# Three regrouped lanes with scratch of their own, attention weights turned by VectorE in 32x32 blocks, normalisation and masks on GpSimd, and a new static order

**Trace summary.** The page is one execution under the profiler, slowest core; times in us unless marked ns, Lnnn a source line. Parts: engine busy times, 40 slices in busy tenths (PEclk is TensorE's granted clock), DMA queues, the critical chain, the costliest instruction groups (busy, mean ns, idle before and its releaser), DMA issues.

```text
span 3147.3 us, 59446 instructions
## 1 busy us (share of the span) xinstructions
PE 3047.3 (97%) x23003; PEld 2126.0 (68%) x23034; DVE 2202.2 (70%) x7047; ACT 1670.7 (53%) x3346; POOL 653.2 (21%) x788
## 2 busy tenths in 40 slices
PE   8999999999999999999999999999999999999999
PEld 5676676666667676666767666676666766667776
DVE  3466767767677776767777677776777777676654
ACT  1335546554665646456464655645465465545534
POOL 0011303113131221213122130312313031121312
PEclk9999999999999999999999999999999999999999
DMA  3000000000000000000000000000000000000000
GB/s 127 18 8 15 1 24 1 25 1 5 21 1 24 1 11 14 1 24 1 24 1 11 15 1 24 1 25 1 4 21 1 24 1 8 1 5 5 2 8 5
DMA packets 28761, 40.48 MB, mean 13 GB/s; under 512 B 1344, under 2 KB 17728, under 8 KB 28224
## 3 DMA queue, kind: packets, MB, share of 16 engines
q1 hardware_dynamic: 28480, 36.67, 3.6%
HBM read 28.28 MB, written 4.19 MB: 10 GB/s over the span
## 4 chain that ended last, share of the span: by engine, by line
PE 68%; DVE 16%; ACT 11%; issue 3%; POOL 2%; another core or an unknown queue 0%; DVEq 0%
PE ps L455 55%; ACT scratch L1096 8%; PE ps L933 6%; DVE scratch L1922 3%; DVE scratch L1424 3%; PE ps L1088 2%; DVE scratch L1418 2%; DVE xn L1421 2%; PE ps L462 2%; DVE stats L1436 1%; ACT L1096 1%; POOL rstd L2131 1%; PE ps L599 1%; ACT adjf L1096 1%; DVE x_in_ln L1421 1%
## 5 line engine op out<-in xcount | busy, mean ns | idle before, releaser
L1096 ACT ACTIVATE scratch<-scratch 128x512 f32<-128x512 f32 (+4 forms) x832 | 569.3, 691 | 132.7 <-DVE scratch L1922 108.2
L455 PE MATMUL ps<-scratch 128*128 128x128 f32 (+6 forms) x4608 | 533.7, 378 | 10.2 <-DVE scratch L1814 5.4
L455 PEld LDWEIGHTS ps<-weights_sb,scratch 128*128 128x128 f32 (+3 forms) x3840 | 451.9, 182 | 131.6 <-issue 104.3
L2153 POOL TENSOR_SCALAR scratch<-scratch 128x512 f32<-128x512 f32 x512 | 362.1, 723 | 759.3 <-DVE scratch L1929 758.6
L455 PE MATMUL ps<-weights_sb,scratch 128*128 128x128 f32 (+3 forms) x3840 | 492.5, 276 | 3.2 <-DVE scratch L1576 2.8
L1096 ACT ACTIVATE scratch<-ps,weights_sb 128x512 f32<-128x512 f32 x368 | 253.2, 688 | 410.0 <-PE ps L455 409.8
L455 PE MATMUL ps<-xT,weights_sb 128*128 128x512 f32 x864 | 439.6, 603 | 2.6 <-DVE scratch L1814 0.4
L455 PEld LDWEIGHTS ps<-scratch 128*128 128x128 f32 (+5 forms) x4608 | 333.9, 159 | 146.6 <-issue 71.0
L1922 DVE CUSTOM_DVE_ANT_0 scratch<-ps,nomask 128x512 f32<-128x512 f32 x512 | 333.3, 682 | 24.7 <-PE ps L455 24.7
L933 PEld LDWEIGHTS ps<-weights_sb,scratch 128*128 128x128 f32 x2048 | 226.1, 141 | 173.8 <-issue 126.5
L2131 POOL TENSOR_TENSOR rstd<-ve,minus_half 128x4 f32<-128x4 f32 x112 | 125.0, 1117 | 936.1 <-DVE ve L1421 936.1
(11 more groups left out here) (174 smaller groups left out, 4613.1 us busy)
## 6 DMA issues: line engine op xcount, KB each, us to landing
adj<-adj SPq DMA_DIRECT2D x16, 1024.0 KB, 5.4
weights_sb<-weights SPq DMA_DIRECT2D x1, 4605.0 KB, 21.7
x_in<-x SPq DMA_DIRECT2D x16, 256.0 KB, 3.1
scratch<-scratch SPq DMA_DIRECT2D x32, 128.0 KB, 2.3
out<-x SPq DMA_DIRECT2D x16, 256.0 KB, 2.3
scratch<-raw SPq DMA_DIRECT2D x1, 1645.0 KB, 11.3
weights_sb<-weights SPq DMA_DIRECT2D x1, 499.0 KB, 5.5
scratch<-raw SPq DMA_DIRECT2D x1, 384.0 KB, 4.3
```

The source lines that it names most:

```text
L455: return pe.matmul(o, lhsT, rhs, start=start, stop=stop, **k)
L1096: return act.activation(o, a, func, **k)
L2153: pool.tensor_scalar(p, p, cut(g, G3_RI + n, 1), 1.0, ALU.mult, ALU.mult).then_inc(s["att_p"], 1)
```

**Old kernel.**

| | busy, us | share of the span | instructions |
|---|---|---|---|
| one run's time (median of three) | 3150.63 | | |
| span of the profiled execution | 3147.3 | | 59446 |
| TensorE weight loads | 2126.0 | 68% | 23034 |
| VectorE | 2202.2 | 70% | 7047 |
| ScalarE | 1670.7 | 53% | 3346 |
| GpSimd | 653.2 | 21% | 788 |

**Reference program.**

```python
x = x + gnn0(layernorm(x), adj)   # g0: 3 steps: aggr = A^T (h W_i); GRU cell
x = x + ffn0(layernorm(x))        # f0: 8 experts, top 2, gelu
x = x + gnn1(layernorm(x), adj)   # g1: attention with leaky relu and mask
x = x + ffn1(layernorm(x))        # f1: slices, 8 heads
x = x + gnn2(layernorm(x), adj)   # g2: mean over neighbours
x = x + ffn2(layernorm(x))        # f2: state space block, 4 chunks
x = x + gnn3(layernorm(x), adj)   # g3: below, two layers
x = x + ffn3(layernorm(x))        # f3: top half of the nodes, gelu

def graph_mha(x, adj_mask, ...):  # 4 heads of 32
    scores = einsum('bqhd,bkhd->bhqk', q, k) * scale
    attn = softmax(where(adj_mask, scores, NEG_INF), axis=-1)
    return einsum('bhqk,bkhd->bqhd', attn, v)
```

**Change tried.**

- The lanes become a: g0, f0; e: g1, f1, g2 and f3 of the graph before; l: f2, g3. Each lane has its own scratch, normalised rows and statistics; PSUM's banks are split 2, 2 and 4. X gets a fourth buffer. The run has 18 steps of the order in place of 17.
- In g3 VectorE turns each 128x512 block of weights in place, in 32x32 blocks (512 instructions). The values are copied by DMA to partitions shifted by 32, 64 and 96, and the product is taken with 32x32 weight tiles: 512 products of 128 columns for a graph in place of 64 of 256 columns. TensorE's 2048 turns and the 512 moves out of PSUM behind them are gone.
- GpSimd takes the normalisation (448 of 128x128) and both adjacency masks (128 of 128x512) from VectorE; ScalarE takes some copies out of PSUM.
- The order strings are new. The filler pairs go from 187, 359, 72 in each of 13 steps, 263 and 413 (2158 pairs) to 360, 428, 271 in each of 13 steps, 564 and 405 (5280 pairs). They may now go to a free quarter of a bank.

```diff
-                def keep_bank(k):
+                def keep_quarter(q):
                     for _ in range(2):
-                        pe.matmul(banks[k][0:P, 0:P], ident_bf[:, :], ident_bf[:, :], start=True, stop=True)
+                        pe.matmul(banks[q // 4][0:P, tile(q % 4)], ident_bf[:, :], ident_bf[:, :], start=True, stop=True)
-                lanes_run(PE_TURNS, ((g0,), (f0, g1, f1, g2), (f2, g3, f3)), prepare, keep_bank)
+                lanes_run(PE_TURNS, ((g0, f0), (g1, f1, g2, f3), (f2, g3)), (f3,), prepare, keep_quarter)
...
-                    for j in range(T):
-                        last = pe.transpose(turn_bank(g, n)[:, tile(j)], probabilities(g, layer, n)[:, tile(j)], ident)
-                    last.then_inc(s["pT_psum"], 1)
...
-                        for h in range(AH):
-                            last = mm(LP[4][h * AD:(h + 1) * AD, 0:2 * P], cut(g, G3_V + j * D, D)[:, tile(h, AD)],
-                                      weights_T(g, h)[:, tile(j, 2 * P)], start=j == 0, stop=j == T - 1, tile_position=(0, h * AD))
+                    for t in range(T):
+                        if t:
+                            yield
+                        for shift in range(BLOCKS):
+                            values = values_at(g, shift, t)
+                            for i in range(BLOCKS):
+                                rows, j = slice(i * AD, (i + 1) * AD), t * BLOCKS + (i + shift) % BLOCKS
+                                for h in range(AH):
+                                    moving = weights_of(g, h).rearrange("p (q n) -> p q n", q=T)[rows, :, tile(j, AD)]
+                                    last = mm(LP[i][h * AD:(h + 1) * AD, 0:P], values[rows, tile(h, AD)], moving,
+                                              start=t == 0 and shift == 0, stop=t == T - 1 and shift == BLOCKS - 1,
+                                              tile_position=(i * AD, h * AD))
                     last.then_inc(s["pv_psum"], 1)
...
-                    v.tensor_copy(pt[:, :, tile(n // AH % 2)], turn_bank(g, n)[:, :].rearrange("p (j n) -> p j n", j=T)).then_inc(s["pT_dve"], 1)
+                def g3_turned(g):
+
+                    for k in range(2 * T * AH):
+                        yield
+                        v.wait_ge(*done("att_p", g, k))
+                        p = probabilities(g, k % (T * AH))
+                        v.transpose(p, p).then_inc(s["att_turned"], 1)
...
-                    v.wait_ge(*done("rstd_ready", g, n - 1))
-                    for t in range(T):
-                        ts(XN[g][:, t, 0:D], src[:, t, 0:D], mv[g][:, t, 0:1], ALU.subtract, rstd[g][:, t:t + 1], ALU.mult)\
...
+                    pool.wait_ge(*done("rstd_ready", g, n - 1))
+                    for t in range(T):
+                        pool.tensor_scalar(XN[lane][:, t, 0:D], X[g][:, t, 0:D], mv[lane][:, t, 0:1], rstd[lane][:, t:t + 1],
+                                           ALU.subtract, ALU.mult).then_inc(s[f"xn_ready{lane}"], 1)
...
+                        pool.tensor_scalar(MASK[:, t, :], ADJ[g][:, t, :], 0, 0, ALU.is_equal, ALU.is_equal).then_inc(s["masks_ready"], 1)
```

More of the change, by code:

```diff
@@ L40 @@
 AH, AD = 4, 32
+BLOCKS = P // 32
 FH = 512
@@ L75 @@
 ]
+QUARTERS = "0123456789ABCDEFGHIJKLMNOPQRSTUV"
 SP_TURNS = (
[L79 to L83, removed]
+    (""),
+    ("leal"),
+    ("leleal"),
+    ("leleal"),
+    ("leleal"),
+    ("leleal"),
+    ("le"),
 )
 PE_TURNS = (
-    ("7777777ppppp777777ap111ap1111aaaa111111aappa111111aa111111111111111111a666666a6666666aaaa666666aa7777777a77777"
-     "7aa777777777777777777a777777a7777777aaaa777777aa7777777a777777aa777777777777777777a777777777777777777777777777"
-     "777eeee7777777e"),
@@ L219, in R @@
             a, n = raw_at[name]
-            return SC[1][0:rows, a:a + n]
+            return SC[2][0:rows, a:a + n]
         def M(name, rows=P):
@@ L227, in cut, with ap @@
             return SC[b][0:rows, at:at + n]
-        def ap(n=512, rows=P, at=0):
-            return AP[0:rows, at:at + n]
+        def ap(i, n=512, rows=P, at=0):
+            return AP[i][0:rows, at:at + n]
         def ep(i, n=512, rows=P, at=0):
@@ L271, in build @@
         lanes = range(LANES)
+        A, E, L = range(3)
         loaded, weights_loaded, raw_loaded, first_step = (
@@ L301, in _ @@
                 v.memset(minus_half[:, :], -0.5)
-                for b in lanes:
-                    v.memset(XN[b][:, :, D:132], 1.0)
+                v.memset(XN[E][:, :, D:132], 1.0)
                 v.memset(ones_bf[:, :], 1.0)
@@ L346, in build, with nth @@
         s = {name: sem(name) for name in per_graph}
-        s.update({f"{name}{b}": sem(f"{name}{b}") for name in per_lane for b in lanes})
-        stored = [sem(f"stored{b}") for b in range(X_BUFFERS)]
+        s.update({f"{name}{lane}": sem(f"{name}{lane}") for name in per_stage for lane in (A, E, L)})
+        stored = [sem(f"stored{b}") for b in range(LANES)]
+        G0, F0, G1, F1, G2, F2, G3, F3 = range(8)
+        LANE = (A, A, E, E, E, L, L, E)
+        FIRST_BANK = (AP[0], AP[0], EP[0], EP[0], EP[0], LP[0], LP[0], EP[0])
+        def nth(g, stage):
+            if LANE[stage] == A:
+                return g + 1
+            if LANE[stage] == L:
+                return 2 * g + 1 + (stage == G3)
+            if stage == F3:
+                return min(4 * g + 7, 4 * graphs)
+            return 4 * g + stage - G1 + (g == 0)
         def done(name, g, k=0):
-            if name in per_lane:
-                return s[f"{name}{g % LANES}"], per_lane[name] * (g // LANES) + k + 1
+            if name in per_stage:
+                each = per_stage[name]
+                stage = k // each + 1
+                return s[f"{name}{LANE[stage]}"], each * (nth(g, stage) - 1) + k % each + 1
             return s[name], per_graph[name] * g + k + 1
@@ L377, in build @@
-        TURN_BANKS = (banks[7], banks[1], banks[2])
-        def turn_bank(g, n):
-            if g == graphs - 1:
-                return TURN_BANKS[n % len(TURN_BANKS)]
-            return LP[0 if n > 2 * AH + 2 and n % 2 else 4]
-        def probabilities(g, layer, n):
-            return cut(g, G3_P + (layer * T * AH + n) % G3_RING * N, N)
-        G0, F0, G1, F1, G2, F2, G3, F3 = range(8)
-        XIN, XN, XT, ADJ, AF, NM, SC, stats, mv, ve, rstd = (
-            per * (graphs // LANES) for per in (XIN, XN, XT, ADJ, AF, NM, SC, stats, mv, ve, rstd))
+            return s[name], per_graph[name] * (g + 1)
@@ new lines, in weights_of, with probabilities, shifted_values @@
+        def weights_of(g, h):
+            if h == AH - 1:
+                return cut(L, PX, T * N)
+            return cut(L, G3_P + h * T * N, T * N)
+        def probabilities(g, n):
+            return weights_of(g, n % AH)[:, tile(n // AH, N)]
+        def shifted_values(g, shift):
+            if shift == 1:
+                return [(XN[L][:, :, 0:D], slice(0, T))]
+            if shift == 2:
+                return [(cut(L, G3_H + N, N).rearrange("p (t d) -> p t d", t=T), slice(0, T))]
+            return [(cut(L, G3_VR, (T - 1) * D).rearrange("p (t d) -> p t d", t=T - 1), slice(0, T - 1)),
+                    (cut(L, G3_Q, D).rearrange("p (t d) -> p t d", t=1), slice(T - 1, T))]
@@ L393, in build, with values_at @@
+        def values_at(g, shift, t):
+            if shift == 0:
+                return cut(L, G3_V + t * D, D)
+            if shift == 1:
+                return XN[L][:, t, 0:D]
+            if shift == 2:
+                return cut(L, G3_H + N + t * D, D)
+            return cut(L, G3_VR + t * D if t < T - 1 else G3_Q, D)
+        XIN, ADJ, NM = (per * (graphs // LANES) for per in (XIN, ADJ, NM))
         X = [X[g % X_BUFFERS] for g in range(graphs)]
-        def mid(at, n=N):
-            return SA[:, at:at + n]
@@ L398, in lane_of @@
-        def lane_of(stages):
-            for g in range(graphs):
+        def lane_of(stages, behind):
+            for g in range(graphs + 1):
                 for stage in stages:
-                    yield from stage(g)
-        def lanes_run(turns, stages, prepare=None, keep_bank=None):
-            run = {lane: lane_of(stages[n]) for n, lane in enumerate("ael")}
+                    at = g - (stage in behind)
+                    if 0 <= at < graphs:
+                        yield from stage(at)
@@ L407, in lanes_run @@
+        def lanes_run(turns, stages, behind=(), prepare=None, keep_quarter=None):
+            run = {lane: lane_of(stages[n], behind) for n, lane in enumerate("aelt"[:len(stages)])}
             run["p"] = prepare() if prepare else iter(())
@@ L409, in lanes_run @@
                 next(run[lane], None)
-            for h in range(graphs + 1):
-                for turn in turns[min(h, 2) if h < graphs - 1 else h - graphs + 4]:
-                    if turn.isdigit():
-                        keep_bank(int(turn))
+            for h in range(graphs + 2):
```

(118 more changed lines are left out.)

742 lines of the change are left out of this document (362 added, 380 removed).

**After the run.** Run time went up by 17.1%.

The changed kernel takes 3689.18 us (median of four runs, 3686.46 to 3690.64) against 3150.61 us of the kernel before beside it: 1.171 times as long, with a 95% interval from 1.169 to 1.173. It is 539 us slower. The time forecast was 3380 us, and 3689 us lies above the range (3120 to 3550).

A forecast was written before the change was run, and what follows sets the result against it. It took TensorE, busy 3047.3 of 3147.3 us, to bound the kernel: 2336.6 us left, plus 683 us of fillers and 295 us of small products, made 3315 us, with 65 us idle 3380 us; range 3120 to 3550 us.

The forecast's parts named there:

- TensorE bounds the kernel, so its busy times can be added and subtracted: Where the change acts, TensorE is busy 3047.3 of 3147.3 us, so better overlap alone can win only 100 us.
- All filler runs, whether or not there is a gap, at 64.7 ns: 683 us: On TensorE, 10,560 new filler products add 683 us, replacing 4316 old ones of 279.3 us.
- 8192 small products at 36 ns: 295 us: On TensorE, the new 32x32 products add 295 us, at 36 ns estimated from 43 ns for the shortest, 64x64.
- The old products with the values: 126.6 us: The old products with the values leave TensorE and take 126.6 us off its busy time.
- 65 us of idle time: TensorE's idle time, added to 3315 us of work to give 3380 us.
- VectorE about even, and off the path, as is GpSimd: VectorE loses 175.9 us of moves and 141.1 us of normalisation, gains 352 us of turns; neither engine is on the path.
- The way to the other side: Small products at about 10 ns (82 us), a fifth of fillers' time in waits: 3020 us; chance of faster 0.18.

**Why the forecast had the direction right and the size wrong.**

The main cause of the 539 us is what TensorE has to get through in each step of the order, which grew from 186 to 218 us: two stretches of 32x32 products with pauses and a low clock, and GpSimd's elementwise work, which TensorE's fixed order waits for. With three quarters of the small products left out the kernel took 3398 us (291 us less), with three quarters of GpSimd's columns left out 3524 us (165 us less), and with both 3180 us, where the kernel before takes 3149 us on the same chip. What is new in it against the kernel before shows with all filler left out of both kernels (3650 against 3198 us): TensorE waits 127 us longer for normalised rows, 118 us are pauses that the kernel before does not have, 81 us are other waits, and it is busy for 126 us more, at a clock of 0.866 in place of 0.961.

The direction was right by luck. In the forecast's sum the filler, the products of the identity that nobody reads, grew by 683 - 279 = 404 us; without that the sum gives 2976 us, faster than the kernel before. Leaving all filler out of the changed kernel gave 39 us.

- **TensorE bounds the kernel, so its busy times can be added and subtracted.** This failed, and it is the step at which the forecast went wrong. It was read from 97% busy, but filler is counted as busy. With the filler left out, the kernel before has TensorE busy for 90% of 3196 us and takes only 1.5% longer, and the changed kernel has it busy for 83% of 3648 us and takes 39 us less. What sets the step is a chain that goes from engine to engine in a fixed order.
- **All filler runs, whether or not there is a gap, at 64.7 ns: 683 us.** The number was near: 772.3 us by the trace, for 11102 products at 69.6 ns. As a price it was wrong: leaving all of them out gave 39 us. They stand for the most part in waits that exist anyway, and they hold up the clock: without them it was 0.866 in place of 0.947, and the remaining products took 3015 us in place of 2632 us. With one filler product in place of two at each place the kernel took 3619 us, 70 us less, so the second one did cost something.
- **8192 small products at 36 ns: 295 us.** Too low: 406.8 us busy and 120.5 us of pauses, 64 ns each. The 36 ns was scaled from rows that count instructions (126.6 us / 1024, 10.9 us / 256), and an f32 product is two of them. By the instruction it was not too low, 24.8 ns busy; their number, 16384 in place of 8192, and the pauses made the term wrong. The price is not a constant either: 31 ns a product in a stretch with a quarter of them, with no pause.
- The Trainium skill, "TensorE: Matmul & The Clock Gate", section "Measured speedup vs the span model", gives a pack of tiles the time of one product and some 4 ns for each further one. An estimate by it with this trace's 336 ns is (336 + 60) / 16 = 24.8 ns an instruction; the long stretches agree (406.8 us / 16384 = 24.8 ns without the pauses), the short ones do not (62.7 us / 4096 = 15.3 ns, with their mean of 287 ns the estimate is 21.7 ns).
- **The old products with the values: 126.6 us.** Half of them were overlooked. Heads 1 and 3 have their turned weights in another tile, and their row, the same 1024 instructions and 126.6 us, is listed under its name. Attention's old price on TensorE was 304.8 + 253.2 = 558 us by the rows, its new one 527 us with the pauses: almost nothing was saved there. Nor are the small products dearer than what they replaced, so of the 291 us that three quarters of them cost, what the rows show as new against the kernel before is the pauses and the lower clock.
- **65 us of idle time.** This was set without a reason but that it is under the 100 us of before. It was 281.5 us, of which 120.5 us are the pauses ahead of small products and 101 us ended behind GpSimd (its normalised rows 81 us, its mask 20 us).
- **VectorE about even, and off the path, as is GpSimd.** For VectorE this was near: 2202.2 us busy before and 2105.8 us now, and the turn of a 128x512 block took 691 ns where 687 ns were assumed. For GpSimd it was wrong: by its busy share, 34%, it looks free, but its work stands between a stage's sum and TensorE's next product, up to 21 us on end. Its price was taken from no row; the masks took 1.94 us each where VectorE took 0.42 us.
- The Trainium skill, "GPSIMD Engine Reference", section "Engine selection", says that one-input elementwise work runs there at roughly the line rate. In this trace that fits the f32 blocks of 128x512 (709 ns, beside 691 ns for VectorE's turn of such a block) and not the int32 masks nor the 128x128 tiles (0.83 us against 0.38 us).
- **The way to the other side**, small products at 10 ns and fillers that cost little, had its second half right and its first wrong by six times (64 ns with the pauses).

As a sum the forecast missed 3686 us of span by 306 us: fillers +89, small products +112, idle time +217, old products -127, the rest +15. That sum closes by construction and explains nothing: its largest term, the idle time, was not worked out at all, and the filler term is not a cause.

Two things stay open. The pauses ended with "issue", which names no cause. They come only in the stretches of small products, each some thousand short instructions with the weight loads, which may mean that TensorE waits for its instructions, but no run here tested it. The instruction queue's packets, 331 in place of 184, do not decide it, since they go with the number of instructions: without filler there are 244, and the pauses are the same (118 us). And how much of GpSimd's part is its slowness and how much its place in the order is not separated: with normalisation and masks put back on VectorE in the given order the kernel took 3678 us, 12 us less, because other waits took the place of those for GpSimd, and an order made for that was not tried.

**What to carry to other kernels.**

Where filler keeps an engine warm, its busy share says nothing of whether it is the bound: run the kernel once without filler, or take the filler's row off before reading the share. In a statically ordered pipeline an engine at 34% can hold a sixth of the chain, so price a moved operation on its new engine by shape and type, and ask what waits for it. A row counts instructions, so before a price is taken from it, count how many instructions one product is. To find what a step is spent on, cutting work in place is cleaner than moving it, since a move puts new waits into the other engine's order; what is new against another kernel is then read by comparing the waits of both, without filler.

**What the runs showed of the hardware.**

- 32x32 products in long stretches come with pauses (95 waits, 120.8 us in all, 1.3 us on average and 2.1 us at most) and, in the step shown, with a granted clock of 0.54 to 0.86 in and just behind them; with a quarter of the products a stretch has no such pause, and the mean clock of the run is 0.986 in place of 0.947.
- An f32 product is two matmul instructions in the trace (8192 small products, 16384 instructions).
- Without the filler between them the same products took 3015 us in place of 2632 us, at a mean granted clock of 0.866 in place of 0.947.
- A GpSimd comparison of 128x512 int32 elements took 1.94 us, and with 128 of the columns 0.65 us; a normalised tile of 128x128 took 0.83 us, and with 32 columns 0.52 us, so by a straight line through the two, an estimate, about 0.4 us of it do not depend on the columns.
